# Dividing the products of gathered pairs and queries anew in the last two elements

## The edit

The pairs that VectorE multiplies become a list by element: the old seven in elements 0 to 5, five in element 6, four in element 7. The counts that semaphores are waited for follow from it. All moments of `PLAN` and `DIFFER` are replaced; of these only a part is shown.

```diff
-FUSED = (0, 1, 3, 4, 6, 7, 9)
-PLAIN = tuple(m for m in range(PAIRS) if m not in FUSED)
-NF, NP = len(FUSED), len(PLAIN)
+FUSED_SETS = ((0, 1, 3, 4, 6, 7, 9), (0, 1, 3, 6, 7), (0, 3, 6, 9))
+FUSED = [FUSED_SETS[n] for n in (0, 0, 0, 0, 0, 0, 1, 2)]
+PLAIN = [tuple(m for m in range(PAIRS) if m not in fused) for fused in FUSED]
...
 DIFFER = {
...
     7: {
...
-        "gather": (18, 21.25, 22.25, 23, 26.25, 28.25, 36.25, 37, 37.5, 39.5), "gather_out": (23.25, 31, 39),
-        "times_q": (31.25, 35.25, 36.25), "load": -24.75, "store_ix": 13.75, "positions": 28.5, "head_weights": 83.25,
+        "gather": (19, 20.25, 24.75, 27, 27.75, 30, 37, 37.5, 40, 40.25),
+        "gather_out": (23, 26.5, 31.75, 34.25, 38.5, 43), "times_q": (27.25, 30.25, 31, 35, 40.75, 40.75), "load": -41,
...
-        "key_out": (19, 21, 28.25, 30, 33, 33.25, 35.5), "add_bias": 94.25,
+        "key_out": (19.25, 26.5, 34.5, 36.25), "add_bias": 98.5,
...
+        def pairs_before(sets, n):
+
+            return sum(len(pairs) for pairs in sets[:n])
+
         def pair_out(eng, b, m):
 
-            if m in FUSED:
-                eng.wait_ge(keyed_done, NF * b.n + FUSED.index(m) + 1)
+            if m in FUSED[b.n]:
+                eng.wait_ge(keyed_done, pairs_before(FUSED, b.n) + FUSED[b.n].index(m) + 1)
             else:
-                eng.wait_ge(gathered_done, NP * b.n + PLAIN.index(m) + 1)
+                eng.wait_ge(gathered_done, pairs_before(PLAIN, b.n) + PLAIN[b.n].index(m) + 1)
...
             def times_q(b, n):
 
-                m = PLAIN[n]
-                pool.wait_ge(gathered_done, NP * b.n + n + 1)
+                m = PLAIN[b.n][n]
+                pool.wait_ge(gathered_done, pairs_before(PLAIN, b.n) + n + 1)
...
             def key_out(b, n):
 
-                m = FUSED[n]
+                m = FUSED[b.n][n]
```

More of the change, by code:

```diff
@@ L146 @@
 PLAN = {
[L147 to L157, removed]
@@ L164 @@
[L164 to L168, removed]
@@ new lines @@
+    "position_turns": -42.25, "position_modulo": -41.25, "position_below": -38.75, "position_wrap": -37.75,
+    "position": -44.5, "position_hi": -44.25, "position_rest": -34.5, "position_mid": -40.75, "position_low": -33,
+    "context": -42.25, "context_out": -47.75, "keys_values": (-40.5, -39.5), "differences": -32.25,
+    "queries": (-37.25, -34.5), "queries_out": (-35, -32.75),
+    "spread": (-30.75, -29, -26, -22.5, -18.25, -14, -9.5, -4.25),
+    "bound": (-28.75, -25.25, -21.25, -13.75, -10.25, -5.5, -1.25, 0.5),
@@ new lines @@
+    "fetch": (-27.25, -22.25, -19, -19, -19, -17.75, -17.25, -13.75, -13.5, -11.25, -7.25, -7),
+    "relu": (-29.5, -27, -26.25, -26, -25.5, -22.5, -22.5, -19.75, -18.25, -15.25, -15.25, -11.75),
+    "cap": (-29.25, -26.25, -26, -25.75, -23.5, -22, -20.25, -15.5, -15, -14.75, -12, -11.5),
+    "gather": (-28.75, -23.5, -21.75, -20.5, -18, -10, -10, -8.75, -5, 0.75), "gather_out": (-23.75, -12.5, -8.25),
+    "times_q": (-19.25, 2.25, 5), "load": -40, "store_ix": -36, "positions": -23.75, "head_weights": 33.5,
@@ new lines @@
+    "load_stream": 31.75, "store": 151.25, "score": (5, 5.75, 6.25, 8.75), "soft_top": 6.5, "soft_less": 7.25,
+    "exponentials": 3.75, "soft_total": 10, "soft_inverse": 12.75, "soft_weights": 13, "prob_hi": 11.25,
+    "prob_rest": 15.5, "prob_mid": 11.5, "prob_low": 19.75,
+    "weights": (24.25, 25.75, 29.25, 30.75, 34.25, 36.25, 39.25, 41.75, 43.75, 45.5),
+    "times_v": (24.75, 27.5, 32.75, 33.25, 34.75, 37, 40.5, 44.75, 45.5, 46.5),
+    "add_values": (30.5, 34.25, 39.75, 40.75, 50.75, 51.75, 53, 55.75), "fold": 56.5, "project": (51.75, 52.5),
@@ new lines @@
+    "residual": 26.5, "finish": 55.5, "moe_stats": 55.75, "moe_moments": 57.75, "moe_norm": 64, "moe_apply": 60.25,
+    "moe_transpose": 60, "mx_t_out": 66.75, "mx_split": 70.25, "mx_upper": 73.5, "mx_lower": 76, "router": 63.25,
+    "logits_add": 69.75, "logits_max": 69.75, "logits_less": 69.75, "moe_exponentials": 71, "moe_total": 70.5,
+    "moe_inverse": 71.25, "moe_weights": 72.25, "best": 72.75, "chosen": 92.5, "others": 80, "gate": 82.5,
+    "gate_split": 84, "gate_turn": 96.75, "gate_out": 94, "gate_bias": 104.5, "bias_out": 95,
@@ L187 @@
[L187 to L197, removed]
@@ L203 @@
[L203 to L207, removed]
@@ new lines @@
+        "context_out": -55.5, "keys_values": (-48.25, -46.5), "differences": -49.25, "queries": (-45.5, -45.5),
+        "queries_out": (-51.75, -49.5), "spread": (-43, -40, -37.5, -34.5, -31.75, -25.5, -20.5, -19.75, -18.5, -16.25),
+        "bound": (-38.25, -33.25, -29.5, -28.5, -25.75, -22.25, -20, -19.5, -16.5, -15.5),
+        "fetch": (-47.25, -46.5, -44.5, -44, -40.5, -40.5, -37.75, -37.5, -34, -31.75),
+        "relu": (-45, -44.25, -42.5, -36, -32.25, -25.5, -24.25, -23.75, -19.5, -17.5),
@@ new lines @@
+        "cap": (-44.5, -42.5, -39.25, -30.75, -29.75, -25, -22.25, -21.25, -19.5, -15.5),
+        "gather": (-40, -37, -36.5, -29.25, -23.75, -20.25, -19.25, -18.25, -16, -16), "gather_out": (-26.25, -19, -14),
+        "times_q": (-47, -39.5, -32.75), "store_ix": -52.5, "positions": -45.75, "head_weights": -4.75,
+        "load_stream": 2, "store": 89.5, "score": (-11.5, -11.5, -11, -8.75), "soft_top": -11, "soft_less": -10.75,
+        "exponentials": -9.75, "soft_total": -10.25, "soft_inverse": -9.5, "soft_weights": -8.5, "prob_hi": -9,
@@ new lines @@
+        "prob_rest": -6.5, "prob_mid": -5.75, "prob_low": -3.75,
+        "weights": (-1.75, 1.25, 2.25, 3.25, 4.75, 7, 11, 14.25, 14.75, 15.25),
+        "times_v": (1.75, 3, 7, 9.5, 10, 11.25, 14.25, 14.5, 15.75, 16.75),
+        "add_values": (-22, -10.5, -10.5, -3.75, -1.25, 0, 6.5, 6.75), "fold": 13.25, "project": (19.5, 20),
+        "residual": -8.5, "finish": 25.5, "moe_stats": 25.75, "moe_moments": 27, "moe_norm": 23.75, "moe_apply": 28.5,
+        "moe_transpose": 27.75, "mx_t_out": 27.25, "mx_split": 33, "mx_upper": 32.75, "mx_lower": 37.75,
@@ new lines @@
+        "router": 29.25, "logits_add": 32, "logits_max": 33.25, "logits_less": 33.75, "moe_exponentials": 32.75,
+        "moe_total": 35.25, "moe_inverse": 36.25, "moe_weights": 37.75, "best": 40.75, "chosen": 41.25, "others": 41.25,
+        "gate": 41.5, "gate_split": 52.5, "gate_turn": 61.25, "gate_out": 55.75, "gate_bias": 64.75, "bias_out": 59,
+        "expert": (38.25, 38.25, 39.5, 40.75, 43.75, 49, 50.5, 56.75),
+        "weigh_job": (44.25, 44.25, 38.5, 41, 50.75, 58.5, 59, 61.25), "add_parts": (60.75, 62.5), "add_experts": 71.75,
@@ new lines @@
+        "key_out": (-29.75, -28.5, -20.75, -20.5, -17, -15.5, -14.25), "add_bias": 70.75,
+    },
+    1: {
+        "norm_stats": -68, "norm": -69.5, "norm_apply": -61, "x_transpose": -63.25, "xn_t_out": -65.25, "xn_split": -52,
+        "xn_upper": -46.25, "xn_lower": -59.75, "offsets": -62, "position_turns": -57.75, "position_modulo": -57.25,
+        "position_below": -57.25, "position_wrap": -53.5, "position": -61.75, "position_hi": -59.5,
+        "position_rest": -49, "position_mid": -47.5, "position_low": -37.25, "context": -65, "context_out": -67.25,
+        "keys_values": (-59, -46.75), "differences": -40.5, "queries": (-39.5, -38.5), "queries_out": (-37, -34.75),
+        "spread": (-34.5, -32.25, -28, -27, -25, -23, -22.5, -20.75, -16.75, -15.5),
+        "bound": (-32.75, -31.5, -30.75, -28.25, -24.75, -20.5, -18.5, -18.25, -12.75, -10.5),
+        "fetch": (-50.25, -49.25, -40.75, -40.5, -39.25, -38.75, -37.25, -37, -36, -24.75),
+        "relu": (-33.75, -30.75, -29.5, -29, -26.5, -24.5, -22.5, -20, -19, -18.5),
+        "cap": (-32, -30.25, -29.25, -28.75, -24.75, -23.25, -22.5, -19.5, -18.75, -18.25),
+        "gather": (-32.5, -28, -25, -24.5, -22.75, -21.5, -17.75, -16.75, -14.5, -12.25),
+        "gather_out": (-25, -19.5, -15.25), "times_q": (-41, -30.75, -29.75), "store_ix": -53.25, "positions": -45,
+        "head_weights": 10.5, "load_stream": 11.5, "store": 100.25, "score": (-8.25, -5.5, -5.5, -5.5),
+        "soft_top": -4.75, "soft_less": -4.75, "exponentials": -9.25, "soft_total": -2.25, "soft_inverse": -0.75,
+        "soft_weights": 2, "prob_hi": -4.5, "prob_rest": 4.75, "prob_mid": -4, "prob_low": 6.25,
+        "weights": (4, 8.25, 9, 10.5, 11, 12.5, 13.75, 15.75, 18, 19.25),
+        "times_v": (9, 10, 10.5, 12.5, 13.75, 15.5, 17.75, 19.25, 21.25, 25.5),
+        "add_values": (9.5, 10, 10.25, 11.25, 15, 24.5, 26.5, 27.5), "fold": 29.75, "project": (24.75, 25.25),
+        "residual": 10.75, "finish": 31.5, "moe_stats": 36.25, "moe_moments": 36.75, "moe_norm": 34.75,
+        "moe_apply": 39.5, "moe_transpose": 37.5, "mx_t_out": 33.75, "mx_split": 42.25, "mx_upper": 38.75,
+        "mx_lower": 45.5, "router": 42, "logits_add": 42.5, "logits_max": 43, "logits_less": 44, "moe_exponentials": 39,
+        "moe_total": 44.25, "moe_inverse": 44.25, "moe_weights": 44.25, "best": 44.75, "chosen": 44.75, "others": 47.5,
```

(121 more changed lines are left out.)

226 lines of the change are left out of this document (42 added, 184 removed).

## The computation

```python
off = einsum('bqd,ed->bqe', Qp, Woff) + boff          # 16 heads x 5 positions per query
loc_x = mod(ref + off + loc, sign_lens)
x0 = floor(ix); dx = ix - x0
sk = 0.5 * (w0 * gather(Kh, i0) + w1 * gather(Kh, i1))
sv = 0.5 * (w0 * gather(Vh, i0) + w1 * gather(Vh, i1))
scores = einsum('bhqd,bhqkd->bhqk', Qh / sqrt(HD), sk)
ctx = einsum('bhqk,bhqkd->bhqd', softmax(scores), sv)
x = x + ctx @ Wo.T + bo
x = x + sum over the top 2 of 8 experts of weight * (layernorm(x) @ We.T + be)
```

## Baseline

| | before |
|---|---|
| time, median of 3 runs | 388.7 us (388.59 to 391.55) |
| profiled execution, its own time | 391.5 us |
| profiled execution, span of the slowest core | 389.9 us |
| spans of the eight cores | 383.9 to 389.9 us |
| TensorE busy | 336.3 us (86%) |
| VectorE busy | 330.7 us (85%) |
| ScalarE busy | 280.9 us (72%) |
| GpSimd busy | 214.6 us (55%) |
| chain that ended last | TensorE 46%, VectorE 26%, issue 16%, DMA 5%, ScalarE 4% |

### Its profile

The page is one execution under the profiler, slowest core; times in us unless marked ns, Lnnn a source line. Parts: engine busy times, 40 slices in busy tenths (PEclk is TensorE's granted clock), DMA queues, the critical chain, the costliest instruction groups (busy, mean ns, idle before and its releaser), DMA issues.

```text
span 389.9 us, 10347 instructions; the slowest of 8 cores (383.9 to 389.9 us)
## 1 busy us (share of the span) xinstructions
PE 336.3 (86%) x3006; PEld 218.0 (56%) x3006; DVE 330.7 (85%) x743; ACT 280.9 (72%) x400; POOL 214.6 (55%) x199
## 2 busy tenths in 40 slices
PE   2567787889989999999999997889988999878894
PEld 2443345345466566757666664556745765646673
DVE  3698887998999998889999998869889689988753
ACT  1239999999898988997899798679999671221120
POOL 3030387129438566484467766760576638668425
PEclk9989899999999999999999998999999899999979
DMA  6697799689859787956679755877687600200000
GB/s 167 143 259 250 180 259 294 161 241 202 220 171 264 151 248 171 242 145 161 170 213 181 265 135 173 198 174 191 203 203 203 176 20 9 83 7 28 0 29 27
DMA packets 29518, 64.50 MB, mean 165 GB/s; under 512 B 7078, under 2 KB 16022, under 8 KB 29464
## 3 DMA queue, kind: packets, MB, share of 16 engines
q1 hardware_dynamic: 28650, 63.82, 62.3%
q10 hardware_dynamic: 814, 0.02, 0.1%
HBM read 59.96 MB, written 2.49 MB: 160 GB/s over the span
## 4 chain that ended last, share of the span: by engine, by line
PE 46%; DVE 26%; issue 16%; DMA 5%; ACT 4%; DVEq 1%; POOL 1%; SPq 0%; POOLq 0%; ACTq 0%
PE expert_ps L1817 13%; PE gather_ps L1631 11%; DVE clip_d L1140 6%; PE spread_ps L1612 4%; DVE prod_v L1290 4%; DMA clip_r<-units_ix 3%; PE misc L1672 3%; PE misc L1653 3%; DVE gathered L1236 2%; PE spread_ps L1817 2%; PE misc L1686 2%; PE misc L1754 2%; PE misc L1738 1%; DMA room<-in_wq 1%; ACT clip_r L946 1%
## 5 line engine op out<-in xcount | busy, mean ns | idle before, releaser
L946 ACT ACTIVATE clip_r<-clip_r,cons 128x1024 f32<-128x1024 f32 x96 | 108.1, 1147 | 2.6 <-DMA clip_r<-units_ix 2.6
L952 ACT ACTIVATE clip_r<-clip_r 128x1024 f32<-128x1024 f32 x96 | 99.2, 1056 | 1.2
L864 POOL TENSOR_TENSOR sum_v<-sum_v,prod_v 128x512 f32<-128x512 f32 x56 | 73.7, 1325 | 36.8 <-DVE prod_v L1290 36.2
L1140 DVE TENSOR_SCALAR clip_d<-spread_ps 128x1024 f32<-128x1024 f32 x64 | 77.6, 1213 | 6.0 <-PE spread_ps L1612 5.6
L1631 PE MATMUL gather_ps<-clip_r,dkv 128*32 128x256 f32 x768 | 58.7, 392 | 6.4 <-issue 2.6
L1817 PE MATMUL expert_ps<-we_hi,mx_lo 128*128 128x512 f32 x104 | 46.9, 451 | 1.2 <-DVE logits L1349 0.7
L856 POOL TENSOR_TENSOR gathered<-gathered,q_x 128x512 f32<-128x512 f32 x24 | 32.3, 1351 | 28.0 <-ACT gathered L963 27.9
L1612 PE MATMUL spread_ps<-pos,spread 128*128 128x256 bf16 x256 | 39.7, 279 | 8.4 <-DVE clip_d L1140 7.5
L1290 DVE TENSOR_TENSOR prod_v<-misc,gathered 128x512 f32<-128x512 f32 x56 | 38.2, 683 | 7.9 <-PE misc L1653 7.8
L1817 PE MATMUL expert_ps<-we_lo,mx_hi 128*128 128x512 f32 x104 | 42.7, 411 | 0.0
L1817 PE MATMUL expert_ps<-we_hi,mx_hi 128*128 128x512 f32 x104 | 42.6, 410 | 0.0
(11 more groups left out here) (159 smaller groups left out, 650.9 us busy)
## 6 DMA issues: line engine op xcount, KB each, us to landing
clip_r<-units_ix SPq DMA_DIRECT2D x96, 512.0 KB, 7.0
x_sb<-in_x SPq DMA_DIRECT2D x8, 256.0 KB, 7.1
gathered<-in_we SPq DMA_DIRECT2D x4, 512.0 KB, 5.7
stream<-in_x SPq DMA_DIRECT2D x8, 256.0 KB, 5.8
out<-stream SPq DMA_DIRECT2D x8, 256.0 KB, 2.4
ctx_sb<-in_ctx SPq DMA_DIRECT2D x8, 120.0 KB, 6.8
pr_part<-pr_parts SPq DMA_DIRECT2D x24, 40.0 KB, 2.7
wkv_sb<-in_wkv SPq DMA_DIRECT2D x1, 512.0 KB, 6.7
```

Source lines behind the costliest of these rows:

```text
L864: nc.gpsimd.tensor_tensor(s, s, prod_v[:, (m - HP) % VB, :], ALU.add).then_inc(sum_v_done[m % HP], 1)
L946: nc.scalar.activation(clip_of(b, u), clip_of(b, u), ACT.Relu, bias=rowc(R_RAMP), scale=-1.0).then_inc(relu_done, 1)
L952: nc.scalar.activation(clip_of(b, u), clip_of(b, u), ACT.Relu, bias=1.0, scale=-1.0).then_inc(cap_done, 1)
L1140: nc.vector.tensor_scalar(clip_of(b, u), spread_ps[:, :], 0.0, 1.0, ALU.max, ALU.min).then_inc(bound_done, 1)
```

## Expected

VectorE was taken to set the pace behind the last gather. From 388.7 us, 2.0 us off for the last element and no net gain in the middle gave 386.7 us, range 381 to 391.5.

## Timing with the edit

The kernel now needs 1.4% more time.

The changed kernel took 395.75 us (median of 4 runs, 392.25 to 397.52) against 389.61 us for the kernel before on the same chip (median of 4): a ratio of 1.0141, 95% interval 1.0097 to 1.0185. It is slower by about 1.4%. In the profiled executions the cores span 382.1 to 394.2 us, against 383.9 to 389.9 us: the fastest core became faster and most of the others slower, with one program on all of them.

A forecast was written before the change was run, and what follows sets the result against it.

The forecast's parts named there:

- the middle: Middle of the kernel, where all engines' orders change but no work does: no net gain, several us uncertain either side.
- The 2.0 us of the last element: Last element: three pairs moved off VectorE gain 2.0 us at best, 0.7 us if only the chain's piece goes.
- The way to a slower end that was named: Last element's scores wait for GpSimd: last pair 1.2 us longer, a second adds 1.3; with some middle loss, 392 us.
- the room that the prediction read from the busy times: From 310 us, two 20 us stretches: ScalarE busy 11.0 and 4.2, GpSimd 12.1 and 13.2, leaving room for moved pairs.

## Looking back

### Why the prediction was wrong

The prediction was 386.7 us, within 381 to 391.5, with a chance of 0.15 that the kernel is slower by over 1%. It measured 395.75 us, 1.4% slower than before.

**The step that failed: taking the middle at no net gain.** The prediction reckoned only with the last element and let the new orders of all engines count for nothing. It allowed several us of uncertainty, but its range reached only 2.8 us above the 388.7 us that it started from. In the new orders lies the loss: with them and the old division of pairs the kernel took 394.0 us, with the new division and the old orders 390.78 us. The main cause: near 130 us TensorE stands still for 1.8 to 4.6 us on six of eight cores because its next block of instructions (16 KB, 256 instructions) has not arrived. In the profiled executions the mean core is 3.6 us longer than before, and 3.4 us of it lie in the step in which this happens, from the third element's last gather to the fourth's. The block's transfer started 8.1 to 10.2 us after the end of the block before (5.0 to 7.1 us in the kernel before), behind data that kept the DMA engines of these cores 78 to 96% busy from 118 to 130.2 us. Putting 32 one-column matmuls into TensorE's idle start, which does nothing but push all later instructions 129 places on, half a block, brought the time from 395.75 to 389.57 us; 4 longer matmuls in the same place, which push them 17 places, left it at 394.4 us, and moved the gap 17 instructions ahead. Halving the bytes of the row-repeating transfers, with every instruction in place and an output that is no longer the reference's, took the gap away on all cores and gave 390.21 us. A padding can also miss: 64 one-column matmuls, 257 places or one block and one place, left a gap over 1 us on two cores, delayed the first element by 1.8 us and took 396.39 us. Why the old orders' data delayed the block less, with DMA engines 71 to 96% busy in the same stretch, is not settled.

**What a gap costs.** On the slowest core the step to the fourth element's last gather took 46.6 us, against 40.6 to 40.8 us with the 32 matmuls ahead. Of these 5.8 us or more, 4.58 are the gap. On this core the granted clock fell to half (1.2 GHz) while TensorE stood still and was at half until 138.0 us: the first matmuls behind the gap, the four that compute the position offsets, show it, for the changed kernel's core 6 and then for core 4 of the kernel with 32 matmuls ahead, 125 to 140 us (min/median/max ns, first and last start):

```profile
L1737 PE MATMUL misc<-xn_t,wpos x4: 634/634/683, 135.0 to 136.3; 128*80 128x256 f32 x4
```

With the 32 matmuls ahead:

```profile
L1737 PE MATMUL misc<-xn_t,wpos x4: 379/379/415, 130.0 to 130.7; 128*80 128x256 f32 x4
```

That group took 1.96 us instead of 1.06.

**The rest came out even, by luck.** Take the steps from one element's last gather to the next one's. The new orders gained 4.9 us in the step to the sixth element's and lost 1.5 to 2.0 us in each of four others; without the step to the fourth the mean core takes 346.3 us against 346.1. Nothing in the prediction foresaw these terms or that they would cancel. Even with the gap mended by the 32 matmuls (389.57 us; shorter gaps are left elsewhere), the new orders are no faster than the old (ratio 1.0006).

**The 2.0 us of the last element were mis-sized.** The prediction took all three multiplications moved off VectorE, 3 x 0.68 us, as gain. From the last gather to the end the changed kernel's mean core takes 67.8 us, 1.3 less than before (69.16 to 67.83). With the division of pairs alone, all other orders as before, it is 0.4 us less (68.75, with cores from 67.1 to 70.4); the orders alone give 0.9 (68.25). So most of what VectorE was spared at 290 to 322 us did not come out at the end; what took it up there was not tested.

**The way to a slower end that was named did not happen.** The scores were to wait for GpSimd, and the kernel to end at 392 us. From the last gather to the last score takes 6.5 us after and 6.7 before. ScalarE and GpSimd had the room that the prediction read from the busy times (15.4 and 15.3 of 20 us busy from 310 us on). The time ended above that figure, by another road.

### What to carry to other kernels

TensorE's instructions of this long unrolled kernel are read in blocks of 256, and a new order sets every block end against other work and other transfers: where DMA engines are near full, look for stretches in which an engine waits for nothing, and for an instruction transfer that starts inside them. The test is cheap: put instructions that do nothing into the engine's idle start, about half a block of them, counted as the trace counts them, and not so many that they delay the start, beside a control of few instructions. The padding moves all block ends, so look for gaps that it opens elsewhere. Before a reordering is judged or thrown away, know whether it lost by its order or by where its blocks end.

### What the runs showed of the hardware that was not expected

Instruction transfers of TensorE share the DMA engines with data and come late under load. Near 130 us they started 1.5 to 4.2 us after the end of a block with the bytes halved, where the engines were 43 to 56% busy, and 8.1 to 10.2 us on the six stalled cores of the changed kernel, where they were 78 to 96% busy. The busy share alone does not sort them: in the kernel before, 71 to 96% went with 5.0 to 7.1 us. Nor does a late start cost anything by itself: in the changed kernel the transfer ahead of this one started 9.5 to 11.5 us after the end of a block and no core stood still for it, since TensorE was 13.6 to 14.7 us over the block in hand; the next block in hand lasted only 8.5 to 8.7 us. Up to 320 us the changed kernel uses up a block in 7 to 19 us. The Trainium skill, "Runtime: NRT & Kernel Launch", section "Instruction fetch mechanics", says that instructions are refilled in 16 KiB blocks of 256, that the sequencer fetches the next page through its own DMA queue while it executes the current one, and that crossing a block's end is "mostly hidden". The block size agrees with this trace (26 transfers of 16,384 bytes, stops a multiple of 256 records apart, and a shift by 257 places that moved the gap by one instruction). With half the bytes the crossings are hidden, as no stop over 0.3 us is left; in the changed kernel one cost 4.58 us on core 6 with the DMA engines 96% busy, and there the measurement decides.

The kernel before has a smaller gap of the same kind, up to 2.6 us near 252 us on core 4, inside a row of gather matmuls and 2,560 records, ten blocks, behind the place of the one near 130 us; chain of waits (start, length, what):

```profile
250.77 1.01 PE gather_ps L1631 x13
251.78 2.64 issue
254.42 0.62 PE gather_ps L1631 x3
```

And cores with one program differ by 12.1 us in the changed kernel's profiled execution: the six that met a gap of over 1 us near 130 us span 389.2 to 394.2 us, the other two 382.1 and 387.8 us.
